# Attention over two layers: the probability transposes read and write fp32r in place of fp32

### What is the reference?

```python
# layer 0: 4 heads, D = 64
qkv = xt @ Wp.T + bp
attn = softmax(einsum('bihd,bjhd->bijh', q, k) * D ** -0.5, axis=2)
x = (einsum('bijh,bjhd->bihd', attn, v) @ Wo.T + bo + xt)
...
# layer 1: one head, C = 256, after a group norm
attn = softmax(einsum('bnc,bcm->bnm', q, k) * C ** -0.5, axis=-1)
out = einsum('bnm,bmc->bnc', attn, v)
return x + proj_w @ out + proj_b
```

### Which lines change?

`probs` is allocated first, and a second tensor `probs_word` of type fp32r is laid over it at the same address. The transposes read it in place of `probs`, with an fp32r copy of the identity, and write `tbank` under the type fp32r. ScalarE makes the copy of the identity once, at the first filler. ScalarE and VectorE go on reading `tbank` as fp32.

```diff
+        probs_at = (nc.sbuf_base + 31) // 32 * 32
+        probs = sb("probs", [P, 2 * IT, HW])
+        probs_word = nc.alloc_sbuf_tensor_at("probs_word", [P, 2 * IT, HW], F32R, offset=probs_at)
...
-        probs = sb("probs", [P, 2 * IT, HW])
...
+        ident_word = sb("ident_word", [P, P], F32R)
...
                     for q in range(IT):
-                        last = nc.tensor.transpose(tbank[jt % 2][:, q * P:(q + 1) * P],
-                                                   probs[:, buf(u, q), jt * P:(jt + 1) * P], ident[:, :])
+                        last = nc.tensor.transpose(tbank[jt % 2][:, q * P:(q + 1) * P].bitcast(F32R),
+                                                   probs_word[:, buf(u, q), jt * P:(jt + 1) * P], ident_word[:, :])
...
                 act.wait_ge(ring_full, at.of("ring_full", name))
+                if name == "w0":
+                    upper(ident_word[:, :], ident[:, :])
```

### What does the profiler show before the change?

How to read it: one execution, slowest core, us unless ns; L and a number is a source line. 1 busy time by engine, 2 the same in 40 slices (tenths; PEclk the granted TensorE clock), 3 DMA queues, 4 the chain that set the end, 5 groups by cost and what they waited for, 6 DMA issues and landing times.

```text
span 2983.0 us, 48869 instructions
## 1 busy us (share of the span) xinstructions
PE 2817.7 (94%) x15460; PEld 2365.7 (79%) x15460; DVE 2004.4 (67%) x3128; ACT 1806.7 (61%) x3146; POOL 1467.3 (49%) x825
## 2 busy tenths in 40 slices
PE   6899999999999999999999999999999999999978
PEld 5778787787887888878888877878778888788867
DVE  3776766767667576675866757676675766757653
ACT  3775665656657475665756657566575665657552
POOL 2654545554455454554545545454554545545432
PEclk9999999999999999999999999999999999999999
DMA  3220212102121011211202112021210212102000
GB/s 96 52 59 15 55 40 69 40 15 54 40 69 40 23 50 37 69 40 34 56 26 62 40 51 58 15 55 40 69 40 16 54 40 69 40 27 57 17 29 15
DMA packets 45931, 131.80 MB, mean 44 GB/s; under 512 B 8752, under 2 KB 10800, under 8 KB 45616
## 3 DMA queue, kind: packets, MB, share of 16 engines
q1 hardware_dynamic: 45616, 127.96, 16.4%
HBM read 35.66 MB, written 16.78 MB: 18 GB/s over the span
## 4 chain that ended last, share of the span: by engine, by line
issue 45%; POOL 37%; PE 13%; DVE 2%; DMA 1%; ACT 1%; POOLq 1%; SPq 1%; DVEq 0%; ACTq 0%
POOL probs L998 34%; PE ring L468 7%; PE tbank L618 2%; PE acc L468 2%; POOL chan_lo L1018 2%; POOL og_lo L1018 1%; PE acc L652 1%; PE acc L650 1%; DVE negmax L949 1%; POOLq L997 1%; DVE pt_lo L844 0%; DMA k_ll<-k_ll 0%; POOL rstd L1007 0%; DMA q_st<-o_f 0%; ACT pt_hi L689 0%
## 5 line engine op out<-in xcount | busy, mean ns | idle before, releaser
L998 POOL TENSOR_TENSOR probs<-probs,rden 128x1024 f32<-128x1024 f32 x640 | 1219.2, 1906 | 1264.0 <-DVE rden L955 1263.1
L689 ACT ACTIVATE pt_hi<-tbank 128x512 fp32r<-128x512 f32 x1280 | 699.0, 596 | 733.0 <-PE tbank L618 729.7
L844 DVE TENSOR_TENSOR pt_lo<-tbank,pt_hi 128x512 fp32r<-128x512 f32 x1280 | 819.6, 682 | 323.9 <-ACT pt_hi L689 318.4
L949 DVE TENSOR_REDUCE negmax<-ring 128x1 f32<-128x1024 f32 x640 | 778.7, 1217 | 143.9 <-PE ring L468 122.2
L697 ACT ACTIVATE probs<-ring,negmax 128x1024 f32<-128x1024 f32 x640 | 717.3, 1121 | 99.5 <-DVE negmax L949 90.6
L618 PE MATMUL tbank<-ident,probs 128*128 128x128 f32 x5120 | 682.5, 275 | 75.0 <-DVE pt_lo L844 43.8
L618 PEld LDWEIGHTS tbank<-ident,probs 128*128 128x128 f32 x5120 | 593.4, 142 | 192.7 <-DVE pt_lo L844 100.8
L468 PE MATMUL ring<-k_hh,q_st 128*128 128x512 f32 x1024 | 435.1, 425 | 37.3 <-ACT probs L697 32.6
L468 PE MATMUL ring<-k_ll,q_st 128*128 128x512 f32 x1024 | 403.6, 394 | 0.0
L652 PE MATMUL acc<-pt_lo,v_st 128*128 128x512 f32 x1024 | 402.5, 393 | 0.0
L650 PE MATMUL acc<-pt_hi,v_st 128*128 128x512 f32 x1024 | 400.5, 391 | 0.0
(11 more groups left out here) (104 smaller groups left out, 3493.6 us busy)
## 6 DMA issues: line engine op xcount, KB each, us to landing
k_hh<-k_hh SPq DMA_DIRECT2D x96, 256.0 KB, 2.9
k_ll<-k_ll SPq DMA_DIRECT2D x96, 256.0 KB, 4.3
resid<-in_x_dram SPq DMA_DIRECT2D x32, 512.0 KB, 4.2
out_dram<-resid SPq DMA_DIRECT2D x64, 256.0 KB, 2.1
x_stage<-in_x_dram SPq DMA_DIRECT2D x31, 512.0 KB, 3.3
q_st<-q_st SPq DMA_DIRECT2D x32, 256.0 KB, 3.6
q_st<-o_f SPq DMA_DIRECT2D x32, 256.0 KB, 3.8
q_st<-x_stage SPq DMA_DIRECT2D x32, 256.0 KB, 3.3
```

The lines of the kernel that those rows point to most:

```text
L689: return nc.scalar.activation(dst, src, ACT.Identity, **kw)
L844: return nc.vector.tensor_tensor(dst, src, hi.bitcast(F32), ALU.subtract)
L949: nc.vector.tensor_reduce(negmax[:, b:b + 1], ring[ring_of(at, tile)][:, :], axis=AX.X, op=ALU.max, negate=True).then_inc(max_done, 1)
L998: pool.tensor_tensor(probs[:, b, :], probs[:, b, :], rden[:, b:b + 1].to_broadcast([P, HW]), ALU.mult).then_inc(norm_done, 1)
```

### What were the times without the change?

| | |
|---|---|
| time, median of 3 | 2987.33 us (2986.51 to 2987.96) |
| the profiled execution: its own time / its span | 2984.7 us / 2983.0 us |
| mean granted clock of TensorE | 0.992 |
| TensorE matmuls busy | 2817.7 us (94%) |
| TensorE weight loads busy | 2365.7 us (79%) |
| VectorE busy | 2004.4 us (67%) |
| ScalarE busy | 1806.7 us (61%) |
| GpSimd busy | 1467.3 us (49%) |

### Did it help?

New time over old: 0.9875, so faster.

The kernel went from 2987.55 us to 2948.64 us (median of 4 runs, 2946.63 to 2955.74): the ratio is 0.9875, 95% interval 0.9857 to 0.9892. That is 38.9 us faster, where 97 us were forecast: the time lies inside the forecast range of 2820 to 2990 us, but the saving is 40% of the one forecast.

The account below looks back on a forecast made before the run. TensorE was taken as the bound; 5120 faster transposes save 220 or 138 us there, 60% realised gives 132 or 83 us, 97 taken between: 2987 - 97 = 2890 us, range 2820 to 2990.

Parts of the forecast that it names:

- TensorE sets the end: Timeline shown: blocks of eight transposes with matmuls between and no idle time, so TensorE bounds the kernel.
- the change touches nothing but the cost of a transpose: Loop: number of transposes, their waits, ScalarE's eviction and VectorE's subtraction stay; only one transpose's cost changes.
- Four cycles a column for so narrow an fp32r operation: Transposes of 128 columns lose the fast rate: 0.227 in place of 0.110 us, about 3580 us; slower given 0.14.
- the third way: Transposes: engine moves 4-byte words in two passes whatever their name, time stays 2987 us; within 0.2% given 0.18.
- The pitch inside a block: Blocks of eight: from 0.110 us a transpose to about 0.067, or 0.083 if part of the second pass is kept.
- The saving on TensorE: Over 5120 transposes, 220 or 138 us of TensorE time saved.
- 60% of it reaches the end: Whole kernel: 60% of TensorE's saving is realised, 132 or 83 us, with 97 us taken between them.
- the 24 slots with a filler or the matmuls of layer 1: 24 of an image's 40 slots: TensorE has much more to do than VectorE, so they gain all.
- the 16 plain ones: Plain slots: VectorE's maximum and two subtractions take 1.22 + 1.29 of 2.73 us, so they gain next to nothing.

### Why was the prediction right in direction and wrong in size?

**The main cause.** Transposes of 128x128 as fp32r words are issued faster than as fp32: 61 to 85 ns apart in place of 109 ns. With the transposes alone put back to fp32, the moved tiles and the alias kept, the kernel took 2981.7 us against 2987.2 before and 2948.6 with the change. So 33 us of the 38.9 hang on the rate of the transposes, and some 5 us on the rest of the edit (the placement of tiles or code; not settled, 4.5 us of it by slot 0 of the images). The shortfall against the 97 us that were forecast comes first from the saving of a block, which was sized too large (0.171 us measured; it accounts for 32 of the 58 us), then from the clock (16 us) and from the share that reached the end (11 us).

**That TensorE sets the end, and the change touches nothing but the cost of a transpose: right in the main.** In 21 of the 40 slots of an image 0.14 us or more of the 0.171 us a block reached the end (with the clock out of it). But the edit also had the 5 us of placement and changed how often the clock falls.

**Four cycles a column for so narrow an fp32r operation, about 3580 us, given 0.14: it did not come.** Nor did the third way, that 4-byte words go in two passes whatever their name: the pitch fell from 109 ns to 61 to 85 ns.

**The pitch inside a block, put at 67 ns (one cycle a column) or 83 ns (part of a second pass kept): the numbers came, the reason of the second did not.** The first two gaps are 61 and 65 ns, the others 83 to 85 ns. No row had given the 83 ns, and that it was met is luck: from the third transpose on each starts 35 ns after its own weight load, and the loads are 83 to 85 ns apart, so the later gaps seem to be those of the weight loads and not a slower transpose. No run changed the loads alone.

**The saving on TensorE, put at 138 to 220 us: too large, 109 us.** This is the step that failed. The prediction multiplied the saving of one pitch inside a block by 5120. The seven gaps of a block did shrink by 217 ns, from 763 to 546. But the way from the last transpose to the second matmul behind it grew from 342 to 389 ns: the next matmul started 28 ns after the last fp32 transpose, and starts 85 ns after the last fp32r one. Over a whole block with what follows, the saving is 0.171 us, not 8 x 0.027 = 0.21 or 8 x 0.043 = 0.34.

**That 60% of it reaches the end: 50%, and near it by luck.** With the clock out of it (below) the change was worth 54.3 of the 109 us. The prediction held that the 24 slots with a filler or the matmuls of layer 1 gain all and the 16 plain ones next to nothing, for VectorE's work. By the starts in the traces, with the clock out of it, the 24 gained 45 us of a possible 62 (24 x 15 images x 0.171) and the 16 gained 10 of 41: the one share was too high, the other too low. Nor was it mostly VectorE's amount of work. With VectorE's maximum cut to half in both kernels the gain was 60.9 us, not clear of the scatter above 54.3; with VectorE's subtraction behind the fillers cut as well it was 81.1 us, good to some 10 us. What that cut freed sits in good part in slots just behind a filler (slots 2, 8, 10, 23 and 24: 2 us before it, 12.6 us with it). There the next scores need the ring buffer that the filler's result is still being read from, ScalarE first and VectorE then, until 2.4 us after the last matmul of the filler. fp32 transposes filled that time; faster ones leave TensorE waiting 0.11 us in the slot that was looked at. The last 28 us (109 - 81) were not tried; by the slots they lie where the group norm's chain holds TensorE (slots 20 to 22, which gain nothing) and in slots 1, 6, 11, 14 and 37, which gain 0.03 us at most.

**What the prediction left out: the clock.** TensorE's granted clock fell from 0.992 to 0.981 in the mean. It drops to 1.2 GHz for a few microseconds after one or the other of two places in an image where TensorE waits for 1.7 to 2.6 us, and it did so in 19 stretches of 25 us of the loop in place of 5. With 16 useless matmuls an image in these waits the drops of the loop were gone in both kernels; the kernel before went from 2987.2 to 2978.1 us and the changed one from 2948.6 to 2923.7 us. The clock thus took 24.9 - 9.2 = 16 us of what the change had won. The Trainium skill, "TensorE: Matmul & The Clock Gate", section "HAM oscillation — how this bites in real kernels", tells of a kernel whose clock falls again in the waits between its groups of matmuls; the trace agrees, with a granted clock of 0.87 behind waits of 0.91 and 1.80 us. The waits that the page tells of are 3 to 5 us long; here shorter ones were followed by a fall. Why it falls more often after the change is open: the waits are nearly as long in both kernels (0.91 and 1.75 us before), yet behind this pair the clock fell in 10 of 16 images after the change and in none before. In the changed one the drops recur at the same slots every second image (1302, 1661, 2019 and 2377 us, each 358 us apart, two images), so the length of an image may have a part in it; that is only argued.

Put together: of 109 us saved on TensorE, 28 us went to waits that were not tried, 20 us came back with the cut behind the fillers, 7 us with the halved maximum and 16 us with the filled waits; 38 are left, and 38.9 were measured. That this closes proves nothing, as the 28 us are what was left over. The 5 us of the placement are not taken apart in it: they are part of the 81.1 and 54.3 us and of the 38.9. Against the forecast of 97 us, 60% of a saving of 162 us: the saving of a block was too large by 53 us, 32 us at the end (0.6 x 53), the share by 11 us (0.1 x 109), and the missing clock is 16 us. The block's saving was the largest wrong term.

### What carries over to other kernels?

Cost an instruction by its place in the stream, from the start of a group to the start of the second instruction behind it; the pitch inside the group alone overstates a saving. When the bound engine gets faster in a software pipeline, list the paths of fixed length from its own results back to it (here a filler's way through two engines to a free buffer) and compare each with the work that covered it: a saving beyond that cover is lost. And look at where TensorE waits before making it faster: if its clock already falls now and then, it may fall more often, and a few useless matmuls in an existing wait can be worth more than they cost (9 and 25 us here).

### What did the runs show of the hardware?

- Transposes of 128x128 at 2.4 GHz: fp32 109 ns apart; fp32r 61 and 65 ns for the first two gaps of a block, then 83 to 85 ns. The matmul behind them follows after 28 or 85 ns, and the next after 314 or 304 ns. The fp32r ones start 35 ns after their own weight load from the third on, the fp32 ones 107 ns after it.
- Behind a wait of 1.80 us with one of 0.91 us shortly before, in a stream that is otherwise dense, TensorE's clock can fall to 1.2 GHz: a fp32r matmul of 512 columns then starts 0.42 us after the last in place of 0.23 us. It does not fall behind every such pair: in 10 of 16 images of the changed kernel, and in none of the kernel before, whose waits are 1.75 and 0.91 us.
- Adding work to the bound engine, where it waited, made the kernels faster: 240 matmuls of 512 columns by 9.2 us before the change and by 24.9 us after it.
